# A ScalarE table reload moved from behind the gate tanh of step 3 to the end of step 2

**Trace summary.** How to read it: one execution, slowest core, us unless ns; L and a number is a source line. 1 busy time by engine, 2 the same in 40 slices (tenths; PEclk the granted TensorE clock), 3 DMA queues, 4 the chain that set the end, 5 groups by cost and what they waited for, 6 DMA issues and landing times.

```text
span 557.4 us, 20232 instructions
## 1 busy us (share of the span) xinstructions
PE 521.5 (94%) x7376; PEld 480.1 (86%) x7418; DVE 420.2 (75%) x2338; ACT 347.8 (62%) x1297; POOL 32.2 (6%) x85
## 2 busy tenths in 40 slices
PE   8979888899789999999999999999999999989998
PEld 3746676789779999999999999999999998889997
DVE  4536787869877888888888888888989797864442
ACT  2224454677357676767676767776767767666662
POOL 7000000000000000000000000000000000000000
PEclk9689969799959999999999999999999999999999
DMA  8910101001010101010101010101101010100000
GB/s 211 351 11 11 16 6 14 11 7 16 13 15 5 19 3 21 13 20 3 21 14 19 4 19 15 17 8 13 15 15 15 8 15 15 18 2 1 13 6 11
DMA packets 75118, 14.32 MB, mean 26 GB/s; under 512 B 71411, under 2 KB 74111, under 8 KB 74638
## 3 DMA queue, kind: packets, MB, share of 16 engines
q1 hardware_dynamic: 74566, 11.96, 11.8%
q10 hardware_dynamic: 456, 1.08, 0.6%
HBM read 7.78 MB, written 1.05 MB: 16 GB/s over the span
## 4 chain that ended last, share of the span: by engine, by line
PE 75%; DVE 15%; ACT 4%; issue 4%; DMA 1%; SPq 1%; POOL 0%; ACTq 0%; DVEq 0%; POOLq 0%
PE pH L488 21%; PE pY L488 12%; PE pG L488 12%; PE pL L488 9%; PE pV L488 8%; PE pC L580 6%; PE pC L488 4%; PE pS L488 4%; DVE latNlo L990 2%; DVE mx L996 1%; DVE acc L1085 1%; ACT hid L872 1%; DVE ghi L1164 1%; DVE gB L1161 1%; DVE glo L1167 1%
## 5 line engine op out<-in xcount | busy, mean ns | idle before, releaser
L872 ACT ACTIVATE hid<-pH,b 128x256 f32<-128x256 f32 (+1 forms) x320 | 114.8, 438 | 4.9 <-PE pH L488 4.9
L488 PE MATMUL pY<-w,hid 128*128 128x128 f32 x608 | 84.2, 281 | 0.0
L488 PE MATMUL pH<-ghi,w1hi 128*128 128x256 f16 (+1 forms) x320 | 75.9, 253 | 3.1 <-ACT hid L872 1.6
L488 PE MATMUL pH<-glo,w1hi 128*128 128x256 f16 (+1 forms) x320 | 76.0, 254 | 0.0
L488 PE MATMUL pH<-ghi,w1lo 128*128 128x256 f16 (+1 forms) x320 | 75.9, 254 | 0.0
L488 PEld LDWEIGHTS pY<-w,hid 128*128 128x128 f32 x608 | 73.7, 191 | 0.2
L879 ACT ACTIVATE gT<-pG 128x32 f32<-128x32 f32 x128 | 24.6, 192 | 68.2 <-PE pG L488 68.2
L1139 DVE SCALAR_TENSOR_TENSOR gRZ<-gT,g 128x32 f32<-128x32 f32 x128 | 24.4, 190 | 39.2 <-ACT gT L879 37.9
L910 ACT ACTIVATE lC<-lT 128x16 f32<-128x16 f32 x128 | 28.0, 219 | 39.0 <-DVE lT L1176 38.7
L580 PE MATMUL pC<-ident,P 128*128 128x128 f32 x256 | 43.2, 294 | 6.4 <-DVE acc L1085 4.6
L897 ACT ACTIVATE lT<-pL 128x64 f32<-128x64 f32 x128 | 28.8, 225 | 32.1 <-PE pL L488 22.4
(11 more groups left out here) (181 smaller groups left out, 1619.5 us busy)
## 6 DMA issues: line engine op xcount, KB each, us to landing
w<-in_w SPq DMA_DIRECT2D x2, 2048.0 KB, 13.0
qbd<-qh SPq DMA_DIRECT2D x256, 16.0 KB, 1.9
out<-acc SPq DMA_DIRECT2D x16, 64.0 KB, 1.5
xT<-in_xT ACTq DMA_DIRECT2D x1, 960.0 KB, 7.7
hid<-in_WqT SPq DMA_DIRECT2D x1, 512.0 KB, 5.3
hid<-in_Wout SPq DMA_DIRECT2D x1, 512.0 KB, 9.9
lWh<-in_lWh SPq DMA_DIRECT2D x1, 256.0 KB, 2.8
lWx<-in_lWx SPq DMA_DIRECT2D x1, 256.0 KB, 3.1
```

The lines of the kernel that those rows point to most:

```text
L488: return nc.tensor.matmul(o, lhsT=lhsT, rhs=rhs, start=start, stop=stop, skip_group_check=True)
L872: A(hid[:, e % NHID, c, 0:W], pH[half][:, W * at:W * (at + 1)], ACT.Gelu, bias=b1[:, e, c:c + 1], scale=1.0 / SP).then_inc(gelu, 1)
```

**Timings so far.**

- runs: 557.41, 558.43, 561.45 us
- profiled execution: time, span: 559.31 us, 557.4 us
- granted TensorE clock, mean: 0.957 of full speed
- TensorE matmuls, busy: 521.5 us (94%)
- VectorE busy: 420.2 us (75%)
- ScalarE busy: 347.8 us (62%)
- exp reloads by `spare` (L883): table loads: 11, 14.1 us in all, 1283 ns each
- Gelu reloads by `spare` (L918): table loads: 13, 16.7 us in all, 1283 ns each
- idle of ScalarE ahead of gT, ahead of gC: 68.2 us, 19.0 us (128 each)
- chain that ended last: PE 75%, DVE 15%, ACT 4%, issue 4%

**Task.**

```
h  = LSTM(x, h0 = cond)                     # per step: sigmoid i, f, o; tanh g; c = f*c + i*g; h = o*tanh(c)
x1 = x + causal_attention(h)                # 16 heads of 64, latent keys and values of width 32, softmax over time
s  = GRU(x1, h0 = cond)                     # z, r = sigmoid(..); cand = tanh([x, r*h] Wh); h = (1-z)*h + z*cand
                                            # every 4th step the state carried on is tanh(h Wp + bp)
y  = x1 + MoE(s)                            # 8 experts 128 -> 512 -> 128, exact gelu, top 2 by softmax, renormalised
```

**Change tried.** The dummy exp activation moves up by one place among the steps: from step 3, behind gT, to the end of step 2, behind the last cell tanh and ahead of gT of step 3. Its list of steps is lowered by one to match. Step 10 stays in the list and has the activation at its end instead of near its start. All other instructions and waits stay as they are.

```diff
-TO_EXP = [TB + O_S] + [k + 2 for k, half in UPS if half == 0 and (k + 1, 0) not in UPS and k < T]
+TO_EXP = [TB + O_S] + [k + 1 for k, half in UPS if half == 0 and (k + 1, 0) not in UPS and k < T]
...
                 if k >= LAG:
                     setup(k)
-                if k in TO_EXP:
-                    A(spare[:, 1:2], still[:, 0:1], ACT.Exp)
                 for m, e, chunks in UPS.get((k - 1, 0), []):
                     activate(m, e, 0, chunks)
...
                 if k < LAG:
                     setup(k)
+                if k in TO_EXP:
+                    A(spare[:, 1:2], still[:, 0:1], ACT.Exp)
                 if k in TO_GELU:
                     A(spare[:, 0:1], still[:, 0:1], ACT.Gelu)
```

**Estimate beforehand.** It took one ScalarE and VectorE chain to set the time where the change acts, with TensorE the limit again after the transposes; 11 x 0.68 = 7.5 us on 558.4, less half a microsecond, gave 565.5 us, range 562 to 568.

**Effect.** New time over old: 1.0084, so slower.

The changed kernel takes 564.03 us (median of four runs, 563.89 to 564.33) against 558.30 us: ratio 1.0084, 95% interval 1.0057 to 1.0111. The ratio is worked out together with its interval and is not the quotient of the two medians, which is 1.0103. The change makes the kernel slower: the medians lie 5.7 and 8.8 us apart. Both intervals lie above 1, so the direction is clear; whether it is more than 1% is not settled, since the first interval has 1% inside it and the second lies above it.

A forecast was written before the change was run, and what follows sets the result against it.

The forecast's parts named there:

- the reload was free in its old place: Step 3: the load holds gC back to 331.33, but VectorE reaches gB only at 332.08, so it costs nothing.
- it would start the gate tanh about 0.68 us late: End of step 2: the load overruns ScalarE's 0.77 us idle gap, so gT starts at 330.39, 0.68 us late.
- nothing behind it gives the delay back: Step 3: gRZ, VectorE's whole list, gB and the transposes move by 0.68 us, with no slack behind them.
- the prediction's counter-case: Step 3: ScalarE, rid of 1.4 us, finishes earlier; step 4 regains most of the 0.68 us, ending near 560 us.
- one period's figure holds for all but the first: Steady part: the 0.68 us read in one period applies to 11 periods, 7.5 us on 558.4.
- the first periods lose less: First one or two periods: shorter maxima bring VectorE to gB sooner, so the old place may have cost a little.
- The half microsecond taken off: Deduction from the 7.5 us because the new place costs less in the first one or two periods.

**Why the prediction was right, and where its steps missed.**

**The cause.** Put at the end of step 2, the table reload overruns ScalarE's idle time and delays the gate tanh of step 3. VectorE's list of that step is worked through in order, and it begins with the instruction that needs that tanh. That list is the longest path to the transposes of step 4, so nearly the whole delay goes into the time: 0.82 to 0.47 us in each of 11 periods, 7.1 us in all, measured in each period over the stretch from the gate tanh of step 2 to that of step 4. The kernel went from 558.30 to 564.03 us, and in a second comparison from 557.79 to 566.62 us. The run that shows it gives VectorE something to do in its wait, a 0.70 us transpose of the same list. With it the kernel takes 554.78 us with the reload in the new place and 554.82 us in the old one, and those 11 stretches differ by 0.36 us instead of 7.12.

**That the reload was free in its old place: right.** The prediction said that it held the candidate tanh back, but that VectorE came to that result later still. The proof is the changed kernel: there the reload is gone from ahead of the candidate tanh, which ends 1.27 us before VectorE wants it, and yet VectorE's time from the gate tanh to that point stayed the same (2.34 us after 2.37).

**That it would start the gate tanh about 0.68 us late: right for the period it was read from.** In the period that the prediction read, the step from the cell tanh to the gate tanh grew from 0.99 to 1.64 us, which is 0.65 us. The length came from a reload in a like place, and held: the gate tanh starts 1.40 us after the load does, after 1.41 us forecast. Three plain copies, 1.56 us together, in the same place made the kernel 7.0 us slower (565.45 us against 558.40), and one of 0.6 us, which fits the idle time, cost nothing that shows (558.43 us against 557.79, a ratio of 1.0007 with an interval of 0.9987 to 1.0026), so what counts is how long ScalarE is taken, not the table.

**That nothing behind it gives the delay back: right.** Of the 0.65 us in that period 0.63 were lost. The exps came earlier against the rest of the step, as the prediction's counter-case said: they start 1.30 us after the gate tanh in the changed kernel, 1.79 us before. But the cell tanh behind them waits for VectorE, and its wait grew from 0.59 to 1.06 us. The head start turned into a wait.

**That one period's figure holds for all but the first: wrong in its form, near in its sum.** 7.5 us less half a microsecond gave 7.0 us; measured were 7.1. But the loss isn't even. From the start of the cell tanh to that of the gate tanh the kernel before has 0.64 us in the first of these periods, 0.99 us in the one that was read, and 1.15 us in the last. In part that is since the score matmuls, which TensorE does ahead of the gates, grow with the number of keys (0.32 us on the chain ahead of the first, 0.66 us ahead of the last). With the load it is 1.66, 1.64 and 1.64 us. So the gate tanh is late by 1.02, 0.65 and 0.49 us. Over the 11 periods that adds up to 7.5 us, the same as 11 times 0.68: that the one period read lies near the mean of all is luck.

**That the first periods lose less: wrong.** They lose the most, 0.82 and 0.80 us. The prediction's reason was that VectorE comes to the candidate tanh sooner there, so that the old place had cost a little. It had cost nothing even in the first period: from the first instruction of its list to the one that takes the candidate tanh, VectorE needed 1.52 us with the reload in the old place and 1.53 us with it gone from there. What counts is the idle time, which the prediction had not read in these periods, and it is shortest in the first. The half microsecond taken off came near the mark by luck: of the 7.5 us by which the gate tanhs are late, 7.1 were lost. 0.2 of the difference lies in the first period, where VectorE was still busy with the step before when the gate tanh was ready in the kernel before, so that its first 0.2 us of delay held nothing up.

**The sum against the medians.** The medians lie 5.7 and 8.8 us apart, and the stretches with the reload hold 7.1. The rest goes with the clock that TensorE was granted, in the early part of the run above all: two profiled executions of the same changed kernel had a mean of 0.92 and 0.85 of full speed ahead of the first moved reload of the steady part, and reached it at 122.53 and at 126.20 us. Between runs whose granted clock is the same within 0.001, the two kernels are 7.0 us apart at the highest clock (seven and three runs) and 5.9 to 7.1 us at four lower ones, with a single run of the changed kernel at each of these. The sum of the stretches repeats better: 86.93 and 86.87 us for the changed kernel, 79.74 to 79.88 us in three traces of kernels in which nothing overruns ScalarE's idle time. The chance of 0.76 that the prediction gave to a loss of over 1% is neither borne out nor refuted by the two comparisons (ratios 1.0084 and 1.0154); 7.1 us are 1.3% of the time before.

**What to carry to other kernels.**

Before putting work into the idle time of an in-order engine, compare the shortest such time over all periods with the whole length of the work, and look at which list the delayed instruction opens: here from the cell tanh to the gate tanh there were 0.64 to 1.15 us, and with the load it took 1.64, ahead of VectorE's longest list. The reload was free behind the gate tanh, where the consumer of what it delayed came later still. Where such a delay can't be avoided, let the waiting engine do independent work of its own list ahead of the wait. And compare runs at the same granted clock, or matched stretches of two traces, before a difference of 1% is believed or explained.

**What the runs showed that was not expected.**

Moving VectorE's transpose ahead of the wait for the gate tanh made the unchanged kernel faster too, 554.82 us against 558.40, though it was expected to change nothing. VectorE's timeline of the last of these periods, in the kernel before and then with the transpose early (hlo ends VectorE's work of the step before, gB is the instruction that takes the candidate tanh):

```profile
447.76 0.18 DVE L1184 TENSOR_TENSOR hlo<-hfull,hhi 128x16 f16<-128x16 f32 x1
448.18 0.19 DVE L1139 SCALAR_TENSOR_TENSOR gRZ<-gT,g 128x32 f32<-128x32 f32 x1 [0.24 <-ACT gT L879]
...
448.64 0.65 DVE L996 TENSOR_REDUCE mx<-pH 128x4 f32<-128x480 f32 x1
449.32 0.71 DVE L990 STREAM_TRANSPOSE latNlo<-latlo 32x512 f16<-32x512 f16 x1
...
450.45 0.18 DVE L1161 TENSOR_TENSOR gB<-gRZ,gC 128x16 f32<-128x16 f32 x1
```

```profile
442.96 0.18 DVE L1187 TENSOR_TENSOR hlo<-hfull,hhi 128x16 f16<-128x16 f32 x1
443.17 0.71 DVE L990 STREAM_TRANSPOSE latNlo<-latlo 32x512 f16<-32x512 f16 x1
...
444.37 0.65 DVE L996 TENSOR_REDUCE mx<-pH 128x4 f32<-128x480 f32 x1
444.93 0.16 DVE L1033 TENSOR_SCALAR lg<-pV 128x8 f32<-128x8 f32 x1
...
445.20 0.17 DVE L1164 TENSOR_TENSOR gB<-gRZ,gC 128x16 f32<-128x16 f32 x1
```

From hlo to gB it is 2.69 us in the first and 2.24 us in the second, and the period's stretch is shorter by as much (7.60 and 7.14 us). 0.24 us of it is a wait of VectorE for the gate tanh that the kernel before does have in late periods. Another 0.12 us is the seam ahead of the transpose: the transpose starts 0.68 us after the start of the 0.65 us row maximum, while the instruction that follows the maximum in its stead starts 0.56 us after it, inside its run. A further 0.11 us lies just ahead of gB, which starts 0.31 us after the start of the copy before it in the first and 0.20 us in the second. The seams do not come with every transpose. In the first of these periods it writes partitions 0 to 31, in all the others it starts at partition 32 or above; in the first it starts 0.20 us after the start of a 0.28 us row maximum, inside its run, and moving it gained nothing there (6.70 us after 6.68). Whether it is the partitions that matter was not tried. Over the 11 periods the stretches went from 79.81 to 76.54 us.
